# A Mamba-2 layer with an FP4 feed-forward: decays by 128-row matmuls, D times x on ScalarE, and a new call order

**Trace summary.** The page is one execution under the profiler, slowest core; times in us unless marked ns, Lnnn a source line. Parts: engine busy times, 40 slices in busy tenths (PEclk is TensorE's granted clock), DMA queues, the critical chain, the costliest instruction groups (busy, mean ns, idle before and its releaser), DMA issues.

```text
span 82.6 us, 1487 instructions; the slowest of 8 cores (80.3 to 82.6 us)
## 1 busy us (share of the span) xinstructions
PE 76.1 (92%) x548; PEld 65.1 (79%) x548; DVE 64.4 (78%) x127; ACT 43.6 (53%) x79; POOL 34.5 (42%) x56
## 2 busy tenths in 40 slices
PE   0899999999999989999999999999999969999950
PEld 0886999988777855957697886999899939999940
DVE  0276689899999996997949997979789888997030
ACT  6000291529996499559910701645595789945000
POOL 5435029954204940067009104279106705925400
PEclk9999999999999999999999999999999999999999
DMA  0989999970000000000000000000000000000303
GB/s 0 222 154 270 312 315 325 317 256 15 0 0 0 0 0 0 4 0 0 0 8 0 0 0 0 4 12 0 0 0 0 0 0 8 0 0 0 127 0 127
DMA packets 2905, 5.11 MB, mean 62 GB/s; under 512 B 337, under 2 KB 2130, under 8 KB 2642
## 3 DMA queue, kind: packets, MB, share of 16 engines
q1 hardware_dynamic: 2898, 5.02, 20.8%
HBM read 4.50 MB, written 0.52 MB: 61 GB/s over the span
## 4 chain that ended last, share of the span: by engine, by line
PE 78%; issue 7%; POOL 7%; ACT 3%; DVEq 1%; DVE 1%; POOLq 0%
PE ps_d L819 9%; PE ps_d L656 8%; PE ps_z L806 7%; PE ps_m L774 5%; POOL cs_heads L357 5%; PE ps_z L792 5%; PE ps_m L889 4%; PE ps_d L825 4%; PE ps_z L875 4%; PE ps_m L671 3%; PE ps_m L777 3%; PE ps_m L875 2%; PE ps_t L744 2%; PE ps_z L889 2%; PE ps_t L875 2%
## 5 line engine op out<-in xcount | busy, mean ns | idle before, releaser
L656 PE MATMUL ps_d<-ident 128*128 128x128 f32 x30 | 7.0, 414 | 2.4 <-POOL ident L438 2.4
L376 POOL TENSOR_TENSOR rstd_y<-rstd_y,minus_half 128x1 f32<-128x1 f32 x4 | 3.2, 806 | 14.0 <-DVE rstd_y L1092 14.0
L656 PEld LDWEIGHTS ps_d<-ident 128*128 128x128 f32 x30 | 6.4, 318 | 3.1 <-POOL ident L438 2.4
L1067 DVE SCALAR_TENSOR_TENSOR xbc<-ps_m,params,xbc 128x510 f32<-128x510 f32 (+2 forms) x12 | 8.3, 741 | 0.4 <-ACT xbc L482 0.4
L527 ACT ACTIVATE decay<-ps_m 128x512 f32<-128x512 f32 x10 | 5.4, 595 | 4.9 <-PE ps_m L774 4.0
L819 PE MATMUL ps_d<-wout,yg 128*128 128x256 f32 x32 | 7.8, 386 | 0.0
L819 PEld LDWEIGHTS ps_d<-wout,yg 128*128 128x128 f32 x32 | 5.8, 190 | 1.0 <-issue 0.2
L371 POOL TENSOR_TENSOR xdt<-x_tok,dt 128x512 f32<-128x512 f32 x3 | 3.1, 1041 | 7.5 <-ACT x_tok L520 7.5
L806 PE MATMUL ps_z<-gmat,xdt 128*64 128x128 f32 x96 | 6.2, 278 | 0.0
L671 PE MATMUL ps_m<-xn_h,wx_p 128*128 128x256 f32 (+1 forms) x24 | 5.7, 322 | 0.0
L357 POOL TENSOR_TENSOR cs_heads<-params,cs_l 128x1024 fp32r<-128x1024 f32 x2 | 3.8, 1902 | 4.7 <-DVE cs_s L1058 4.7
(11 more groups left out here) (183 smaller groups left out, 235.0 us busy)
## 6 DMA issues: line engine op xcount, KB each, us to landing
up_raw<-up_q SPq DMA_DIRECT2D x1, 1024.0 KB, 10.8
dn_raw<-down_q SPq DMA_DIRECT2D x1, 1024.0 KB, 13.0
xin<-x SPq DMA_DIRECT2D x2, 256.0 KB, 3.9
wx<-w_x SPq DMA_DIRECT2D x1, 512.0 KB, 7.2
wz<-w_z SPq DMA_DIRECT2D x1, 512.0 KB, 8.2
wout<-w_out SPq DMA_DIRECT2D x1, 512.0 KB, 13.7
out<-outb SPq DMA_DIRECT2D x4, 128.0 KB, 1.7
wx<-w_x SPq DMA_DIRECT2D x1, 264.0 KB, 5.7
```

What stands on the lines that cost most here:

```text
L656: pe.matmul(bank[:, 0:P], ident[:, :], ident[:, :], start=True, stop=True)
L1067: dve.scalar_tensor_tensor(a[:, :, back:], p[:, :, 0:SEQ - back], cw[:, j, TAPS - 1 - back:TAPS - back], a[:, :, back:], ALU.mult, ALU.add ...
```

**Timings so far.**

| | before |
|---|---|
| time, median of 3 runs (lowest to highest) | 84.97 us (84.73 to 92.18) |
| span of the profiled execution, slowest core | 82.6 us (fastest core 80.3) |
| mean granted TensorE clock of that core | 1.000 |
| TensorE matmul busy | 76.1 us, 92% |
| VectorE busy | 64.4 us, 78% |
| ScalarE busy | 43.6 us, 53% |
| GpSimd busy | 34.5 us, 42% |
| chain that ended last, TensorE's share | 78% |
| one ScalarE exponential of 128x512 | 595 ns |

**Reference program.**

```python
z, xBC, dt_raw = split(layernorm(u) @ W_in.T)
x, B, C = split(silu(causal_conv4(xBC) + conv_b))     # 8 heads of 64; B and C have 128 columns
dt = softplus(dt_raw + dt_bias)
dA = dt * -exp(A_log)                                 # cs = running sum of dA over tokens
# y[l] = sum over s <= l of (C[l] . B[s]) * exp(cs[l] - cs[s]) * dt[s] * x[s]   + D * x[l]
yg = y * silu(z)
x1 = u + (yg * rsqrt(mean(yg * yg) + eps) * rms_w) @ W_out.T
# weights rounded to MXFP4: power-of-two scale for 32 values, grid 0, .5, 1, 1.5, 2, 3, 4, 6
out = x1 + gelu(layernorm(x1) @ q(up) + up_bias) @ q(down) + down_bias
```

**Change tried.**

- The decays: the operand `cs_s` gets one 128-row copy for each sequence, with zeros in the rows of the other sequence, where 64 rows were used. The mask and the identity that adds it are float32r, where they were bfloat16.
- D times x: sixteen TensorE products with a diagonal matrix (`skip`, `diagonal`) become sixteen ScalarE activations of 128x128 that write PSUM with D as scale (`seed`).
- w_x: its rounded B/C part goes from VectorE to ScalarE, its rests from VectorE to GpSimd.
- B and C are computed by kinds of product: rounded times rounded first, the one with the rest of w_x last.
- The rows (dt_bias, A_log, down_bias) come by a DMA that repeats them over the partitions, where a TensorE product spread them.
- FP4: the clamp goes to GpSimd; two integer steps on VectorE (add, and) become one (add and subtract 1.5 * 2^32).
- The calls stand in a new order on all five engines, with other warm-up matmuls.

```diff
-            sp.dma_start(row_in[:, :], rows.unsqueeze(0)).then_inc(ld_rows, 16)
+            sp.dma_start(spread[:, :], rows.unsqueeze(0).broadcast_to([P, N_ROWS])).then_inc(ld_rows, 16)
...
             # GpSimd
+            def clamp(w):
+                pool.wait_ge(q_step[w], Q_UNIT)
+                pool.tensor_scalar(q_c[w][:, :], q_c[w][:, :], FP4_TOP, -FP4_TOP, ALU.min, ALU.max).then_inc(q_step[w], 1)
...
             rstd_norm(0, 0)
             rstd_norm(0, 1)
-            split_z(0)
-            split_z(1)
-            diagonal()
+            low_bc()
+            low_x(0)
+            low_x(1)
             dt_plus_one()
             dt_lost()
             dt_end()
-            spread_cs(0)
-            spread_cs(1)
+            split_z(0)
+            split_z(1)
+            scale_out()
+            spread_cs(0, 0)
+            spread_cs(0, 1)
+            spread_cs(1, 0)
+            spread_cs(1, 1)
             chunk_in(1)
-            scale_out()
             rstd_gated(0)
             chunk_in(2)
+            clamp(0)
+            rstd_norm(1, 0)
+            residual_bias(0)
             rstd_gated(1)
...
             # ScalarE
+            def seed(c):
+                if c == 0:
+                    act.wait_ge(silu, XT)
+                    act.wait_ge(zs, KI)
+                if c >= 2:
+                    act.wait_ge(yg_ok, c - 1)
+                for m in range(KI):
+                    last = act.activation(ps_y[c % 2][:, tok(m)], xbc[:, X_TILE + m, tok(c)], ACT.Copy, scale=d_skip[:, m:m + 1])
+                last.then_inc(seeded, 1)
...
             silu_x(5)
+            seed(0)
             table("natural_log_exp_and_others")
             chunk_decay(0)
+            chunk_turned(1)
             chunk_decay(1)
-            chunk_turned(1)
             chunk_decay(2)
+            seed(1)
+            squares(0)
             q_abs(1)
             chunk_turned(2)
-            squares(0)
             chunk_decay(3)
+            seed(2)
             chunk_decay(4)
...
             # TensorE, chunk_decay(b)
                 for half, ps in enumerate(ps_seg[b]):
-                    last = pe.matmul(ps[:, :], cs_s[r, tok(i if i == j else SEQ_TILES)],
-                                     cs_heads[r, j, half * 512:half * 512 + 512], start=True, stop=i != j)
+                    pe.wait_ge(cs_spread, 2 * j + half + 1)
+                    last = pe.matmul(ps[:, :], cs_s[:, s, tok(i if i == j else SEQ_TILES)],
+                                     cs_heads[:, j, half * 512:half * 512 + 512], start=True, stop=i != j)
                     if i == j:
-                        last = pe.matmul(ps[:, :].rearrange("p (h q) -> p h q", q=P), ident_b[:, :],
-                                         never_b[:, :].unsqueeze(1).broadcast_to([P, HEADS // 2, P]), start=False, stop=True)
+                        last = pe.matmul(ps[:, :].rearrange("p (h q) -> p h q", q=P), ident_r[:, :],
+                                         never_r[:, :].unsqueeze(1).broadcast_to([P, HEADS // 2, P]), start=False, stop=True)
...
-            pe.wait_ge(const_step, 9)
+            pe.wait_ge(const_step, 2)
             stay_warm(WARM_UP)
-            spread_rows()
+            stay_warm(1)
+            stay_warm(1)
             stay_warm(1)
             stay_warm(1)
             stay_warm(1)
             turn_tile(0, 0, ps_xn, xnT)
             turn_tile(0, 1, ps_xn, xnT)
+            stay_warm(1)
+            stay_warm(1)
+            stay_warm(1)
             turn_tile(0, 2, ps_xn, xnT)
             turn_tile(0, 3, ps_xn, xnT)
-            stay_warm(4)
-            in_bc(0)
-            in_bc(1)
+            stay_warm(1)
+            in_bc(0, 0)
+            in_bc(0, 1)
+            in_bc(1, 0)
+            in_bc(1, 1)
+            in_bc(0, 2)
+            in_bc(1, 2)
...
+            chunk_turn(0)
+            chunk_decay(0)
             chunk_cb(0)
-            chunk_decay(0)
+            chunk_turn(1)
             chunk_decay(1)
-            chunk_turn(0)
-            skip(1)
-            skip(0)
-            chunk_turn(1)
             chunk_decay(2)
+            chunk_turn(2)
             chunk_y(0)
+            chunk_decay(3)
             chunk_cb(1)
-            chunk_turn(2)
-            chunk_decay(3)
             out_proj(0)
             square_sum(0)
             chunk_y(1)
+            chunk_turn(3)
             chunk_decay(4)
-            skip(2)
-            chunk_y(2)
             out_proj(1)
             square_sum(1)
+            chunk_y(2)
             chunk_decay(5)
...
```

More of the change, by code:

```diff
@@ L46 @@
 E_X = HEADS + CONV
-SHARED = ()
 WARM_UP = 8
@@ L76 @@
 Q_SCALES = Q_AMAX + 3
-Q_UNIT, Q_CLAMP, Q_UP, Q_CUT, Q_DONE = (Q_SCALES + i for i in range(1, 6))
+Q_UNIT, Q_CLAMP, Q_STEP, Q_DONE = (Q_SCALES + i for i in range(1, 5))
 E_BC = HEADS + 2 * D_STATE
 N_ROWS = 2 * HEADS + D
[L82 to L89, removed]
 def block_of(b):
     return b // len(BLOCKS), *BLOCKS[b % len(BLOCKS)]
-def pooled(b):
-    s, i, j = block_of(b)
-    return s in POOLED and i != j
 def heads(ap):
@@ L267, in mamba_ffn_layer @@
         cs_hi, cs_in, dtx, x2hi, gelu = sem("cs_hi"), sem("cs_in"), sem("dtx"), sem("x2hi"), sem("gelu")
-        xtok, ex, sq, cb_kept = sem("xtok"), sem("ex"), sem("sq"), sem("cb_kept")
-        tap_in, dt_ok, cs_spread = [sem(f"tap_in{j}") for j in SHARED], sem("dt_ok"), sem("cs_spread")
+        xtok, ex, sq, seeded = sem("xtok"), sem("ex"), sem("sq"), sem("seeded")
+        dt_ok, cs_spread = sem("dt_ok"), sem("cs_spread")
         rs = [sem("rs1"), sem("rs2")]
-        diag_ok, rsy, x1b_ok = sem("diag_ok"), sem("rsy"), sem("x1b_ok")
+        rsy, x1b_ok = sem("rsy"), sem("x1b_ok")
         g_ok = [sem(f"g_ok{b}") for b in range(ALL_BLOCKS)]
@@ L293, in split_low, with per_block, q_blocks @@
                                  ALU.subtract).then_inc(glo[s][p], 1)
[L295 to L308, removed]
+        def per_block(ap):
+            return ap.unsqueeze(1).broadcast_to([P, HEADS, P])
         def low(engine, dst, src, high):
             return engine.tensor_tensor(dst, src, high.bitcast(F32), ALU.subtract)
-        def q_blocks(w, order="p t q b", q=q_x):
-            return q[w][:, :].rearrange(f"p (t q b) -> {order}", q=QBLOCK, t=(KF, KD)[w])
+        def q_blocks(w, q=q_x):
+            return q[w][:, :].rearrange("p (t q b) -> p t q b", q=QBLOCK, t=(KF, KD)[w])
         def q_spread(scale, w):
@@ L352, in rstd_norm, with spread_cs @@
                                    ALU.pow).then_inc(rs[n], 1)
[L354 to L358, removed]
-                                   ALU.mult).then_inc(cs_spread, 1)
[L361 to L365, removed]
+            def spread_cs(i, half):
+                pool.wait_ge(cs_in, 1)
+                n = HEADS // 2
+                at = cs_heads[:, i, half * n * P:(half + 1) * n * P].rearrange("p (h q) -> p h q", h=n)
+                pool.tensor_tensor(at, row_head[:, half * n:(half + 1) * n].unsqueeze(2).broadcast_to([P, n, P]),
+                                   cs_l[:, tok(i)].unsqueeze(1).broadcast_to([P, n, P]),
+                                   ALU.mult).then_inc(cs_spread, 1)
             def chunk_in(c):
@@ L430, in _, with low_bc @@
[L430 to L437, removed]
+            def low_bc():
+                pool.wait_ge(wbchi, 1)
+                low(pool, wx_p[:, 1, :, 0:E_BC], wx[:, :, 0:E_BC], wx_p[:, 0, :, 0:E_BC]).then_inc(wbclo, 1)
@@ L439, in _ @@
                                pattern=[[-1, P]], channel_multiplier=1).then_inc(const_step, 1)
+            pool.memset(eps[:, :], EPS).then_inc(const_step, 1)
+            pool.memset(minus_half[:, :], -0.5).then_inc(const_step, 1)
+            pool.memset(never[:, :], NEVER).then_inc(const_step, 1)
+            pool.memset(tri[:, :], 1.0).then_inc(const_step, 1)
+            pool.memset(after[:, :], 1.0).then_inc(const_step, 1)
+            pool.memset(one[:, :], 1.0).then_inc(const_step, 1)
@@ L440, in _ @@
+            pool.memset(dA_rows[:, :, :], 0.0).then_inc(const_step, 1)
+            pool.wait_ge(const_step, 9)
             pool.affine_select(out=tri[:, :], in_=tri[:, :], compare_op=ALU.is_ge, fill=0.0, base=0,
                                pattern=[[1, P]], channel_multiplier=-1).then_inc(const_step, 1)
-            for below in (never, after):
+            for below in (after, never):
                 pool.affine_select(out=below[:, :], in_=below[:, :], compare_op=ALU.is_gt, fill=0.0, base=0,
@@ L452, in _ @@
             dt_end()
-            spread_cs(0)
-            spread_cs(1)
+            split_z(0)
[5 more added lines that the diff above has]
+            spread_cs(1, 1)
             chunk_in(1)
-            scale_out()
             rstd_gated(0)
             chunk_in(2)
+            clamp(0)
+            rstd_norm(1, 0)
+            residual_bias(0)
             rstd_gated(1)
-            rstd_norm(1, 0)
             chunk_in(3)
+            rstd_gated(2)
             rstd_norm(1, 1)
```

(195 more changed lines are left out.)

133 lines of the change are left out of this document (42 added, 91 removed).

**Effect.** New time over old: 1.017, so slower.

The changed kernel took 86.26 us (median of 5 runs, 86.08 to 86.99), the kernel before 84.98 us in the same set of runs: a ratio of 1.017 with a 95% interval of 1.0105 to 1.0234. It is slower by 1.3 us, where 81.2 us was forecast. The interval lies wholly above 1 and reaches across 1.02, so the change made the kernel slower, and whether by over 2% isn't told.

What follows compares the result with a forecast made beforehand. The prediction took TensorE to set the pace from 30 us on. Gains of about 7 us, with 3.3 us taken off for what is given back, led to 81.2 us, range 79.0 to 84.0 us.

Steps and rivals of the forecast that it cites:

- The step that failed: From 30 us on TensorE sets the pace, so a matmul removed there shortens the end unless another engine takes over.
- the clause about another engine: From 30 us on: removing a TensorE matmul shortens the end "unless another engine takes over"; no size given.
- The terms that TensorE gives up: TensorE's D times x products, decay halves and row-spreading product: about 7 us saved in all.
- A half of a diagonal decay block: TensorE decays: 0.42 + 0.32 us falls to 0.47 us; eight halves save 2.2 us, four off-diagonal ones at most 0.7.
- the product that spreads the rows: TensorE at the start: 1.20 us leaves, warm-up matmuls fill part, about 0.7 us stays as gain, an estimate.
- The 3.6 us of D times x: TensorE: sixteen records take 1.79 us, so all 32 records of these products, 3.6 us, leave the engine.
- The term that was given back: 3.3 us taken off the gains for GpSimd's later w_z split, ScalarE's seeds and the clamps on GpSimd.
- GpSimd's split of w_z: GpSimd comes to it near 19.5 us and ends near 23.3 us, mostly losing the gain made ahead of w_z products.
- GpSimd's reciprocal root: The clamp on GpSimd stands ahead of this root, which the next output projection waits for; within the 3.3 us.
- Four seeds on ScalarE: ScalarE, each chunk: estimated at 1 us; the first set delays the first decay, so TensorE idles there.
- The way to the other side: ScalarE's seeds and GpSimd's clamps become the chain from SiLU through four chunks, each losing 1.5 us more: 87 us.
- the two cases given 0.15 and 0.08: Whole kernel time: within 2% of the kernel before, chance 0.15; slower by over 2%, chance 0.08.

**Why the prediction was wrong.**

The forecast was 81.2 us (79.0 to 84.0) from 84.97 us; the changed kernel took 86.26 us.

**The main cause.** The changed kernel isn't paced by TensorE but by VectorE (49% of the chain that ended last, TensorE 24%), and GpSimd, to which work was moved, holds VectorE's operations: one from SBUF to SBUF that meets an operation of GpSimd is often kept until GpSimd's is over. With nothing changed but the two FP4 clamps put back on VectorE the kernel took 83.79 us instead of 86.26: 2.5 us less, with more operations on VectorE. Beside the clamps (1.89 us each) a 128x128 maximum had taken 1.72 us and a normalisation 1.54 us, and each ended about 0.1 us behind its clamp; with the clamps gone from GpSimd they took 0.20 and 0.40 us. A second cost is D times x on ScalarE: with it back on TensorE alone the kernel took 84.36 us, 1.9 us less. Part of that is TensorE's clock. From VectorE's first FP4 step to its last operation ahead of the feed-forward layer, cores at the full clock took 36.3 us with D times x on ScalarE and 35.7 us with it on TensorE; two cores of the changed kernel whose clock fell between 60 and 70 us took 37.8 us, and with the products back no core's clock fell there. Whether the gains from the clamps and from D times x add up wasn't run. Nor were the new order of calls, the move of w_x's rests and the one-step rounding run alone, so what each of them costs or gives stays open.

**The step that failed.** It was that from 30 us on TensorE sets the pace, "so a matmul removed there shortens the end unless another engine takes over". The page showed TensorE at 92% and the chain on it, and the clause about another engine was not worked out. Between 30 and 65 us, on a core at the full clock, VectorE was busy 29.9 of 35 us before, and 33.75 of 35 us after, with TensorE down from 34.9 to 29.3 us. Only some 5 us stood free on VectorE there, and holds and later operations took nearly all of it.

**The terms that TensorE gives up** were right in themselves. A half of a diagonal decay block went from 0.42 + 0.32 to 0.24 + 0.23 us, as forecast. The decays alone in the kernel before, with GpSimd's next step started behind the four cs_s operations, gave 82.72 against 84.63 us: 1.9 us of the 2.2 to 2.9 us forecast. At the start, where 0.7 us was forecast for the product that spreads the rows, TensorE reached its first 512-column product with w_x 7.4 us behind the first normalisation instead of 8.8 (core 5), with the new order of B and C in it too; VectorE came to its first FP4 step 2.5 us later all the same. The Trainium skill, "TensorEngine Tiling (Array Packing)", section "Key Properties", says that changing the tiling mode drains TensorE; the shorter starts with 128 rows, where 64-row and 128-row matmuls had taken turns, agree with it, though no run here parts the rows from the masks' type. The 3.6 us of D times x left TensorE too, but were worth less than nothing to the time.

**The term that was given back** was put at 3.3 us and was far too small: with the 7 us of gains that were forecast it would have had to be 8.3 us. It named the wrong things for the most part. GpSimd's split of w_z was said to end near 23.3 us and ended at 21.15 us, since the dt steps had come earlier. The clamps were taken for a delay of GpSimd's reciprocal root; in fact that root wasn't waiting for them (behind the first clamp, which ended at 47.17 us, GpSimd idled for 0.25 us ahead of one root and 1.10 us ahead of the next until VectorE had their inputs), and it was VectorE that they held. Four seeds on ScalarE were put at 1 us and took 1.25 us. What was missing altogether is that a VectorE operation can be held by GpSimd's: ahead of `up_x` two dA_rows operations took 1.38 us together instead of 0.29, three of the four cs_s operations over 1 us each instead of 0.3 to 0.4. From the first normalisation to `up_x`, VectorE's first FP4 step, the changed kernel needed 24.7 us against 22.2 us on core 5 (24.2 to 24.8 against 21.5 to 23.3 over all cores). With the clamps on VectorE and GpSimd's step beside cs_s begun behind all four of them, it was 22.1 to 22.8 us; the kernel as a whole took 84.35 us then and wasn't quicker than with the clamps alone moved back, because later operations were held instead.

**What could have been read before.** In the trace of the kernel before, one operation of 128x8 elements (`a_neg`) takes 1.25 us on core 4, where GpSimd's rest of w_z runs beside it:

```profile
13.17 1.61 POOL L312 TENSOR_TENSOR wz_l<-wz,wz_h 128x512 fp32r<-128x512 f32 x1
...
13.55 1.25 DVE L1001 TENSOR_SCALAR a_neg<-a_exp_b 128x8 f32<-128x8 f32 x1
```

On core 5 it comes before GpSimd's work begins:

```profile
11.57 0.17 DVE L1001 TENSOR_SCALAR a_neg<-a_exp_b 128x8 f32<-128x8 f32 x1
```

A duration that differs by seven times between two cores at one clock is the sign of a hold. The other direction stood there too: GpSimd's `rstd_y`, of 128x1 elements, took 1.47 us at 41.29 us beside a product on VectorE and 0.56 us at 48.72 us (core 5).

**The way to the other side** was given as ScalarE's seeds and GpSimd's clamps becoming the chain, at 87 us. Both parts named did cost time, and the number came near by luck. It was made of 1.5 us lost in each of four chunks, while the stretch of the chunks was 1.7 us shorter than before (core 5); the losses lay ahead of it (2.5 us) and in the feed-forward part (0.7 us), and the clamps cost by holding VectorE and not by being a chain of their own. As for the chances, 0.77 stood on a gain of over 2%; the measured ratio of 1.017 (1.0105 to 1.0234) lies between the two cases given 0.15 and 0.08.

**What to carry to other kernels.**

Before work is moved to GpSimd, list what VectorE does at that time: operations from SBUF to SBUF can be held for as long as the GpSimd operation lasts, and a GpSimd operation by VectorE's. Operations with an input in PSUM weren't held in these runs, nor were the statistics of the normalisation (0.42 us beside GpSimd and without it). When the engine at 92% is relieved, ask first how much the engine at 78% has free in the same stretch, since the gain ends there. A later start can be the faster one: a wait that kept GpSimd off two short VectorE operations was worth 5.5 us. It need not be: the same wait in the changed kernel with its clamps moved back brought nothing, as other operations met instead.

**What the runs showed of the hardware that was not expected.**

- An operation of VectorE from SBUF to SBUF can be held to the end of GpSimd's, however short it is: 64x128 elements took 0.34 us alone and 1.92 us beside a cs_heads operation, 128x128 casts to float32r took 1.3 us beside the w_x rests and 0.22 us alone.
- VectorE holds GpSimd as well: one element in each partition took 0.55 us alone and 1.53 us beside a 1.18 us product of VectorE.
- The clock can part cores that run the same program. With the same 1.03 to 1.05 us gap ahead of it, TensorE's granted clock stayed at 1.00 on four cores and fell to 0.74 to 0.96 in stretches between 60 and 70 us on two, which cost them 1.5 us.
- The hold grows on its way. Two held operations (3.3 us more) left TensorE without work for 4.40 us; its next 128x512 matmuls started 0.43 us apart instead of 0.235, at the lower of the two clock levels (0.50 of the full clock from 34 to 38 us); the kernel without that hold was 5.5 us faster.
- Whether a hold happens can differ between cores that run the same program at the same clock. In the kernel before, core 4 began `up_x` at 29.76 us and core 5 at 27.89 us: 0.8 us of it is a later first normalisation (6.49 and 5.68 us), and of the other 1.1 us `a_neg`, held on core 4 alone, can be all (1.25 us against 0.17).
